# Routing eight sequences at a time, and expert dispatch begun in the attention's drain, in a gated attention and expert kernel

**Profiler page.** The page is one execution under the profiler, slowest core; times in us unless marked ns, Lnnn a source line. Parts: engine busy times, 40 slices in busy tenths (PEclk is TensorE's granted clock), DMA queues, the critical chain, the costliest instruction groups (busy, mean ns, idle before and its releaser), DMA issues. The chain is left out here.

```text
span 1710.0 us, 50836 instructions
## 1 busy us (share of the span) xinstructions
PE 1462.1 (86%) x16928; PEld 1215.9 (71%) x16928; DVE 1418.6 (83%) x3262; ACT 1174.2 (69%) x2289; POOL 979.9 (57%) x1478
## 2 busy tenths in 40 slices
PE   3899999999999999999999999995498888888881
PEld 3677777777777777777777777773498888888880
DVE  3789999999999989999899998986677877777853
ACT  3777878778787787877878778775365555555540
POOL 3565666666666666666666666652115555555556
PEclk9999999999999999999999999997599999999995
DMA  3135321221212212122121221210258888788876
GB/s 99 51 95 159 113 94 63 73 80 61 92 61 73 80 61 92 61 74 80 61 92 61 74 79 61 92 39 32 59 164 259 264 267 267 246 270 260 269 226 215
DMA packets 137543, 210.47 MB, mean 123 GB/s; under 512 B 16624, under 2 KB 69872, under 8 KB 137456
## 3 DMA queue, kind: packets, MB, share of 16 engines
q1 hardware_dynamic: 106736, 142.29, 26.4%
q0 software_dynamic: 12288, 33.57, 6.6%
q10 hardware_dynamic: 18432, 33.56, 5.4%
HBM read 125.47 MB, written 83.89 MB: 122 GB/s over the span
## 5 line engine op out<-in xcount | busy, mean ns | idle before, releaser
L597 DVE TRANSPOSE_TENSOR_REDUCE part_max<-ST 128x16 f32<-128x512 f32 x512 | 320.9, 683 | 22.8 <-PE ST L843 22.3
L425 ACT ACTIVATE probs_t<-ST 128x512 f32<-128x512 f32 x512 | 264.2, 604 | 20.6 <-PE ST L858 17.2
L1204 POOL DMA_INDIRECT first<-eo_d,code x128 | 133.3, 1041 | 195.3 <-DVE xr L1316 94.1
L870 PE MATMUL PO<-probs_t,v_aug 128*32 128x128 f32 x4096 | 167.5, 280 | 51.0 <-ACT probs_t L425 38.3
L870 PEld LDWEIGHTS PO<-probs_t,v_aug 128*32 128x32 f32 x4096 | 97.0, 109 | 105.5 <-ACT probs_t L425 80.4
L1327 PE MATMUL GU<-we_hi,s_hi 128*128 128x256 f32 x512 | 156.6, 306 | 0.0
L336 POOL TENSOR_TENSOR k_rot<-k_cos,k_sin 128x256 f32<-128x256 f32 x64 | 46.8, 732 | 173.6 <-DVE k_sin L635 173.6
L1328 PE MATMUL GU<-we_hi,s_lo 128*128 128x256 f32 x512 | 145.9, 285 | 0.0
L1329 PE MATMUL GU<-we_lo,s_hi 128*128 128x256 f32 x512 | 145.8, 285 | 0.0
L1204 POOL DMA_INDIRECT second<-eo_d,code x128 | 121.7, 951 | 41.4 <-issue 36.5
L1327 PE MATMUL EO<-we_hi,h_hi 128*128 128x256 f32 x256 | 79.4, 310 | 62.2 <-ACT h_hi L1219 36.9
(11 more groups left out here) (155 smaller groups left out, 5725.3 us busy)
## 6 DMA issues: line engine op xcount, KB each, us to landing
eo_d<-eo ACTq DMA_DIRECT2D x128, 256.0 KB
x_in_sb<-x SPq DMA_DIRECT2D x64, 256.0 KB, 2.8
c_in_sb<-ctx_t SPq DMA_DIRECT2D x64, 256.0 KB, 2.9
xr_sb<-x SPq DMA_DIRECT2D x64, 256.0 KB, 4.1
x_d<-x SPq DMA_DIRECT2D x64, 256.0 KB, 4.2
xn_d<-xn SPq DMA_DIRECT2D x64, 256.0 KB, 4.3
raw<-xn_d SPq DMA_DIRECT2D x64, 256.0 KB
xr<-x_d SPq DMA_DIRECT2D x64, 256.0 KB
```

The lines of the kernel that those rows point to most:

```text
L425: act.activation(probs_t[:, b, i].rearrange("p j q -> p (j q)"), ST[i][:], ACT.Exp) \
L597: dve.tensor_reduce(part_max[:, i, 0], ST[i][:].rearrange("p (c l) -> p c l", l=32), AX_X, ALU.max, apply_transpose=True).then_inc(M["part ...
L870: last = pe.matmul(PO[32 * j:32 * j + 32, i * SEQ:(i + 1) * SEQ], v_aug[:, n.par, b, head], probs_t[:, b, i, j], start=True, stop=True)
L1204: pool.indirect_dma_start(out=dst[:, n.turn(3)], out_offset=None, in_=D["eo_d"][n.group].rearrange("r e c -> (r e) c"), in_offset=bass.Ind ...
```

**Starting point.**

| | before |
|---|---|
| time, median of 3 runs | 1710.23 us |
| time of the profiled execution | 1711.83 us |
| span of the profiled execution | 1710.0 us |
| TensorE busy | 1462.1 us (86%) |
| VectorE busy | 1418.6 us (83%) |
| ScalarE busy | 1174.2 us (69%) |
| GpSimd busy | 979.9 us (57%) |
| mean granted TensorE clock, of full speed | 0.965 |

**Task.**

```python
x = x + tanh(g_xattn) * xattn(layernorm(x), ctx, ctx, wq, wk, wv, wo_w, wo_b)  # |q - k| <= 64
x = x + tanh(g_ffn) * ffn(layernorm(x), w_router, w_fc, w_gate, w_proj)

# ffn, for each sequence:
p = softmax(x @ w_router)                    # 16 experts
top, experts = top_k(p, 2)
place = rank of the token among those sent to its expert   # first choices first; 16 places an expert
h = silu(x_e @ w_gate[e]) * (x_e @ w_fc[e])
y = sum over the two experts of top * (h @ w_proj[e])[place]
```

**Modification.**

- Routing works on eight sequences at a time instead of four; its operations stand in every fourth step. The scratch tiles double in width, and `same_as` and `mark` share memory that was apart before.
- The attention's loop has four pairs a turn instead of two, and begins after 16 steps as before.
- The expert stage's steps are functions of their own. Steps -14 to -2, with the first loads and the dispatch of eight units, run in steps 63 to 67 of the attention's pipeline (63 is the last pair's own); for this the tiles of the dispatch lie over q, k, v and the probabilities, and its PSUM tiles are two of the score tiles.
- The split of the expert weights is spread over more steps of the drain.
- The expert rows are stored from SyncE's queue and no longer from ScalarE's.
- FETCH goes from 13 to 12 and COLLECT from 15 to 14.
- The band mask is kept once and read four times by broadcast.

```diff
-    def run(eng, step):
+    early = {PAIRS - 1: (-14, -13, -12), PAIRS: (-11, -10, -9, -8), PAIRS + 1: (-7, -6), PAIRS + 2: (-5, -4),
+             PAIRS + 3: (-3, -2)}
+
+    def run(eng, step, dispatch):
 
         for c in range(-4, 12):
             step(Pair(0, c))
-        with eng.Fori(6, PAIRS // 2 - 2) as i:
-            step(Pair(i, 0))
-            step(Pair(i, 1))
+        with eng.Fori(3, PAIRS // 4 - 1) as i:
+            for c in range(4):
+                step(Pair(i, c))
         for c in range(PAIRS - 4, PAIRS + 9):
             step(Pair(0, c))
-
-    def quad(s, lag):
+            for u in early.get(c, ()):
+                dispatch(u)
+
+    def octet(s, lag):
 
         n = s - lag
-        return n if n.par == 1 and n.real else None
+        return n if n.c % 4 == 3 and n.real else None
...
-    def four(a, n):
-
-        return a[:, bass.ds((n - 1).n * 2, 4)]
+    def eight(a, n):
+
+        return a[:, bass.ds((n - 3).n * 2, 8)]
...
+        def dispatch(u):
+            if u == -14:
+                sp.wait_ge(M["rest_done"], 8)
+                sp.wait_ge(M["pv_done"], SEQS * 4)
+                for q in xn2_out:
+                    sp.wait_ge(q, 16 * 8)
+            X["sp"](sp, unit_at(u), on_at(u))
...
-            if s.beyond == -1:
-                weight_heads(0, 3)
             if (s - 1).real:
                 attention_head(s - 1)
+            if s.beyond == 0:
+                weight_heads(6, 8)
...
-            if quad(s, 4):
-                find_first(quad(s, 4))
-                compare(quad(s, 4), 0)
-            if quad(s, 5):
-                expert_of(quad(s, 5), 0)
-                drop_first(quad(s, 5))
+            if octet(s, 4):
+                find_first(octet(s, 4))
+                compare(octet(s, 4), 0)
+            if octet(s, 5):
+                expert_of(octet(s, 5), 0)
+                drop_first(octet(s, 5))
...
-            width = 4 * EXPERTS
+            width = 8 * EXPERTS
             pe.matmul(F2[:, 0:width], before[:], one, start=True, stop=True)
             pe.matmul(F2[:, width:2 * width], ones_b[:], one, start=True, stop=False)
             pe.matmul(F2[:, width:2 * width], before[:], two, start=False, stop=True).then_inc(M["ranks_done"], 1)
...
-    LOAD, PICK, HEAD, REST, DISPATCH, GATE, HIDDEN, OUTPUT, FETCH, COLLECT = -14, -11, -11, -10, -9, 0, 2, 3, 13, 15
+LOAD, PICK, HEAD, REST, DISPATCH, GATE, HIDDEN, OUTPUT, FETCH, COLLECT = -14, -11, -11, -10, -9, 0, 2, 3, 12, 14
...
+    def sp_step(sp, unit, on):
+        n = unit(OUTPUT)
+        if on(OUTPUT):
+            sp.wait_ge(M["eo_copied"], n.n + 1)
+            sp.dma_start(D["eo_d"][n.group][:, n.j * 2:n.j * 2 + 2], eo[n.turn(3)][:]) \
+                .then_inc(eo_out[n.turn(3)], 16)
```

More of the change, by code:

```diff
@@ L65, in n @@
     def n(self):
-        return self.i * 2 + self.c
+        return self.i * 4 + self.c
     @property
@@ L368, in less_peak @@
         def less_peak(n):
-            pool.wait_ge(M["peak_done"], n.half + 1)
-            pool.tensor_tensor(four(scaled, n), four(logits, n), each(peak[:]), ALU.subtract).then_inc(M["less_done"], 1)
+            pool.wait_ge(M["peak_done"], n.oct + 1)
+            pool.tensor_tensor(eight(scaled, n), eight(logits, n), each(peak[:]), ALU.subtract).then_inc(M["less_done"], 1)
         def code_of(n, k):
             same, done, read = (("same1_done", "code1_done", "expert1_done"), ("same2_done", "code2_done", "expert2_done"))[k]
-            pool.wait_ge(M[same], n.half + 1)
-            wait_for(pool, M[read], n.half)
-            pool.tensor_tensor(same_as[:, k], same_as[:, k], every, ALU.mult).then_inc(M[done], 1)
+            pool.wait_ge(M[same], n.oct + 1)
+            wait_for(pool, M[read], n.oct)
+            pool.tensor_tensor(same_as[:], same_as[:], every, ALU.mult).then_inc(M[done], 1)
         def place_of(n):
-            pool.wait_ge(M["ranked_done"], n.half + 1)
-            pool.tensor_tensor(four(T["place"], n), ranked[:, 0], ranked[:, 1], ALU.add).then_inc(M["place_done"], 1)
+            pool.wait_ge(M["ranked_done"], n.oct + 1)
+            pool.tensor_tensor(eight(T["place"], n), ranked[:, 0], ranked[:, 1], ALU.add).then_inc(M["place_done"], 1)
         def route(s):
-            if quad(s, 3):
-                less_peak(quad(s, 3))
-            if quad(s, 5):
[L387 to L391, removed]
+            if octet(s, 3):
+                less_peak(octet(s, 3))
+            if octet(s, 5):
+                code_of(octet(s, 5), 0)
+            if octet(s, 7):
+                code_of(octet(s, 7), 1)
+            if octet(s, 9):
+                place_of(octet(s, 9))
         def step(s):
@@ L407, in step @@
                 context_rest(s + 2)
-        run(pool, step)
+        run(pool, step, lambda u: None)
     @block.scalar
@@ L514, in exp_logits @@
         def exp_logits(n):
-            act.wait_ge(M["less_done"], n.half + 1)
-            act.activation(four(scaled, n), four(scaled, n), ACT.Exp).then_inc(M["exp_done"], 1)
+            act.wait_ge(M["less_done"], n.oct + 1)
+            act.activation(eight(scaled, n), eight(scaled, n), ACT.Exp).then_inc(M["exp_done"], 1)
         def weight_heads(first, end):
@@ L569, in step @@
                 input_head(s + 2)
-        run(act, step)
+        run(act, step, lambda u: X["act"](act, unit_at(u), on_at(u)))
     @block.vector
@@ L583, in _ @@
         dve.tensor_copy(before[:], before_f[:]).then_inc(M["setup_dve"], 1)
-        for j in range(4):
-            dve.tensor_copy(band[:, j], band_f[:]).then_inc(M["setup_dve"], 1)
+        dve.tensor_copy(band[:], band_f[:]).then_inc(M["setup_dve"], 1)
         dve.wait_ge(M["w_split"], 2)
@@ L689, in find_peak @@
             dve.wait_ge(M["logits_done"], (n + 1).n)
-            wait_for(dve, M["less_done"], n.half)
+            wait_for(dve, M["less_done"], n.oct)
             dve.sem_inc(M["dve_passed"], 1)
-            dve.tensor_reduce(peak[:], four(logits, n), AX_X, ALU.max).then_inc(M["peak_done"], 1)
+            dve.tensor_reduce(peak[:], eight(logits, n), AX_X, ALU.max).then_inc(M["peak_done"], 1)
         def find_first(n):
-            dve.wait_ge(M["exp_done"], n.half + 1)
-            dve.tensor_reduce(four(total, n), four(scaled, n), AX_X, ALU.add).then_inc(M["total_done"], 1)
@@ L697, in find_first @@
-            dve.tensor_reduce(four(prob[:, 0], n), four(scaled, n), AX_X, ALU.max).then_inc(M["first_done"], 1)
+            dve.wait_ge(M["exp_done"], n.oct + 1)
+            dve.tensor_reduce(eight(total, n), eight(scaled, n), AX_X, ALU.add).then_inc(M["total_done"], 1)
+            dve.tensor_reduce(eight(prob[:, 0], n), eight(scaled, n), AX_X, ALU.max).then_inc(M["first_done"], 1)
         def expert_of(n, k):
-            dve.wait_ge(M[("code1_done", "code2_done")[k]], n.half + 1)
-            dve.tensor_reduce(four(code[:, k], n), same_as[:, k], AX_X, ALU.max) \
+            dve.wait_ge(M[("code1_done", "code2_done")[k]], n.oct + 1)
@@ L702, in expert_of @@
+            dve.tensor_reduce(eight(code[:, k], n), same_as[:], AX_X, ALU.max) \
                 .then_inc(M[("expert1_done", "expert2_done")[k]], 1)
         def compare(n, k):
-            wait_for(dve, M[("expert1_done", "expert2_done")[k]], n.half)
-            dve.wait_ge(M[("first_done", "second_done")[k]], n.half + 1)
-            dve.tensor_tensor(same_as[:, k], rest[:] if k else four(scaled, n), each(four(prob[:, k], n)), ALU.is_equal)                 .then_inc(M[("same1_done", "same2_done")[k]], 1)
@@ L709, in drop_first @@
-        def drop_first(n):
[L710 to L716, removed]
+            if k:
+                dve.wait_ge(M["expert1_done"], n.oct + 1)
+            else:
+                wait_for(dve, M["expert2_done"], n.oct)
@@ new lines, in compare @@
+            dve.wait_ge(M[("first_done", "second_done")[k]], n.oct + 1)
+            dve.tensor_tensor(same_as[:], rest[:] if k else eight(scaled, n), each(eight(prob[:, k], n)), ALU.is_equal)                 .then_inc(M[("same1_done", "same2_done")[k]], 1)
+        def drop_first(n):
+            dve.wait_ge(M["expert1_done"], n.oct + 1)
+            wait_for(dve, M["rest_done"], n.oct)
+            wait_for(dve, M["ranked_done"], n.oct)
+            dve.tensor_tensor(mark, every, each(eight(code[:, 0], n)), ALU.is_equal).then_inc(M["mark1_done"], 1)
+            dve.wait_ge(M["mark1_done"], n.oct + 1)
+            wait_for(dve, M["same2_done"], n.oct)
+            wait_for(dve, M["second_done"], n.oct)
+            dve.scalar_tensor_tensor(out=rest[:], in0=mark, scalar=-4.0, in1=eight(scaled, n),
@@ L717, in drop_first @@
                                      op0=ALU.mult, op1=ALU.add).then_inc(M["rest_done"], 1)
         def find_second(n):
-            dve.wait_ge(M["rest_done"], n.half + 1)
-            dve.tensor_reduce(four(prob[:, 1], n), rest[:], AX_X, ALU.max).then_inc(M["second_done"], 1)
+            dve.wait_ge(M["rest_done"], n.oct + 1)
```

(252 more changed lines are left out.)

336 lines of the change are left out of this document (87 added, 249 removed).

**Estimate beforehand.** The prediction took VectorE to set the attention loop's pace, with TensorE close behind. Its terms, 23 + 13 + 3 - 2 = 37 us saved, gave 1674 us, with 1655 to 1698 as the range.

**Effect.** The edit cost 2.9% of the run time.

| | before | after |
|---|---|---|
| time, median | 1711.13 us (10 runs, 1707.01 to 1713.92) | 1763.43 us (9 runs, 1751.55 to 1766.94) |
| ratio to before | | 1.0293 (95% interval 1.0269 to 1.0317) |
| span of the profiled execution | 1710.0 us | 1759.8 us |
| mean granted TensorE clock | 0.965 | 0.95 |

The kernel became 2.9% slower. Four marks on the two traces cut the span into stretches: the start of the first and of the last `part_max` (attention), the start of the first and of the last gate (expert stage), and the end. These rows show the first four, before and then after, in the views of one tile's instructions: operation, count, durations in ns, first and last start.

A forecast was written before the change was run, and what follows sets the result against it.

The forecast's parts named there:

- Eight sequences at a time win 1.6 us in four pairs, 23 us in all: Attention loop: routing twice the columns at about 1.2 times the time saves 1.6 us in four pairs, 23 us in 60.
- The handover loses 13 us: Drain to first gate: eight units dispatched early put the gate some 7 us after a drain 1 to 2 us longer; 13 us.
- The tail loses 3 us: End of the expert stage: sums one step sooner let the last gathers end one unit earlier, 3 us.
- Gathers and stores against it, 2 us: Expert stage: earlier sums leave gathers one unit less to land, and stores queue behind SyncE's wait; costs 2 us.
- The strongest way to a slower kernel: Expert stage: VectorE stalls, late SyncE stores, 3 us in each of 16 groups, no loop gain; about 1740 us; slower 0.06.

**Why the prediction was wrong.**

The prediction said 1674 us (1655 to 1698), faster; the kernel took 1763.43 us against 1711.13, 2.9% slower. The main cause is the attention's loop on TensorE: four pairs a turn instead of two. At each of the 11 jumps back TensorE is idle for about 3.6 us, 39.5 us in all, with nothing to wait for but its instructions, and behind that the granted clock is about 0.5 for some 3 us. With the kernel before given only this longer loop on TensorE the time rose from 1717.81 to 1774.99 us on one chip, 57 us or 5.2 us a jump; with the changed kernel's TensorE program written out without the loop the time on that chip was 1704.81 us, 13 us under the kernel before. By that ratio, 0.9918, the change without the stall would stand at about 1697 us, at the slow end of the range: the gains that the sum priced came out at about a third.

**The loop's length had no term in the sum.** The prediction put the loop of four pairs a turn at nothing, without a reason, and priced only what stands in it. This is the step that failed; alone it cost 57 us. The two traces show the mechanism: before, no instruction packets between 320 and 1060 us; after, 87 packets with 1.43 MB, 9 in each turn of 76.4 us and one of them in each gap. In the version without the loop, 73 packets came in the same stretch and no gap was there. So the loading keeps ahead of a straight program, and not of this jump back. The Trainium skill, page "Runtime: NRT & Kernel Launch", section "Instruction fetch mechanics", states a buffer of 128 KiB for TensorE, refilled in blocks of 16 KiB, and that a taken branch to a target outside the current window of two pages stalls until the target is fetched. The trace agrees with the blocks (2.36 MB in 144 packets, 16.4 KB each) and with a stall, here 3.57 us. It differs on the two pages (a page is such a block), and the measurement decides: written out, the program takes 73 packets in 740 us, so 7.0 for the 70.7 us of four pairs, and by that estimate a body of two pairs is about 3.5 blocks, yet its jumps back brought no packet and no gap. What length is still free, between some 3.5 and 7 blocks, no run here shows, nor why the loop took 9 packets a turn where the straight program took 7.

**"Eight sequences at a time win 1.6 us in four pairs, 23 us in all."** The sign was right and the size was not: without the loop's stall four pairs take 70.7 us against 71.3, 0.6 us. (60 pairs at 1.6 us in four are 24 us, not 23.) The saving on VectorE is real (it waits up to 1.36 us for the scores in a half that had no wait), but the prediction put the floor of a half, the time at which the score tile is there, at 8.5 us, from a row of score matmuls that starts at 720.96 and that it took as done at about 721.1. In the half before, the maxima waited for the like row and started 0.34 us behind its start, at 712.56:

```profile
712.22 0.62 PE L843 MATMUL ST<-band_sb,ident_b 64*64 64x256 bf16 x8
```

By that the tile was there at 721.30, 0.28 us before VectorE began and not 0.5, and the floor is 8.74 us. Halves with little routing take 8.75 us both before and after, with VectorE idle or not. So VectorE did not set the pace, though the prediction said so: the halves of 8.75 us were already at the floor, and only the part above it, 0.3 to 0.4 us in two halves of four, was there to win. That the floor is the chain through TensorE and ScalarE was argued from the waits; no run moved it.

**"The handover loses 13 us."** It lost 6.8 (63.4 to 56.6 us). The first gate follows the end of the routing after 4.8 us instead of 22.5, even a little better than the 7 us forecast. But the drain, from the last `part_max` (1171.7 and 1220.9) to the last rank of the routing, grew from 40.9 to 51.8 us where 1 to 2 us were forecast. The ranks before and after:

```profile
L742 DVE TENSOR_REDUCE rank<-ranked x32: 269/270/286, 222.3 to 1212.6; 128x128 f32 x24, 128x8 f32<-128x128 f32 x8
```

```profile
L767 DVE TENSOR_REDUCE rank<-ranked x16: 405/407/420, 255.8 to 1272.7; 128x256 f32 x12, 128x16 f32<-128x256 f32 x4
```

In the trace each pair of dispatches is a round between TensorE, ScalarE and VectorE of about 4 us, and the last routing steps stand behind them in the order of the program. That this is the cause was argued: no run took the dispatches out of the drain, and the wider routing and the spread of the weights' split lie there too.

**"The tail loses 3 us."** It lost 3.1 us (41.6 to 38.5).

**"Gathers and stores against it, 2 us."** The stores cost more than that, and the earlier sums nothing. The gather's wait for the stored rows, which was to grow, did not: 15.1 us before and 12.8 us after, in 340 us of the stage. With the gather and the sum one step later again the kernel took 1.0300 of before, with the change 1.0293, so the earlier sums were no loss. With only the stores put back on ScalarE's queue the ratio was 1.0247, about 8 us less, and the expert stage took 438.6 us, against 449.3 us on the same chip with the stores on SyncE and TensorE's attention written out. How these us arise stays open.

**The strongest way to a slower kernel** was named as stalls in the expert stage, with 1740 us. The kernel did become slower, by more than that and not by that way: the expert stage and the tail together came out 7.4 us longer by the two profiles, and the attention 48.9 us.

**What to carry to other kernels.**

Treat the length of a loop body as a resource of the engine that runs it. A longer body saves turns, but it can come to pay a reload at each jump back, here 5.2 us a jump in the chain that sets the pace. After a body was lengthened, look for instruction packets and for idle time put down to "issue" at its head; if they are there, write the loop out or keep it short. Before pricing work taken off the busiest engine, look for parts of the same loop that already lack that work: their length is the floor, and only what lies above it can be won. A store behind a queue's wait for something else goes out late, here by 0.39 us in the mean; that this alone makes a kernel slower wasn't shown.

**What the hardware showed that was not expected.**

- A TensorE loop of two pairs a turn had no instruction packet from 320 to 1060 us; the same work in four pairs a turn had about 9 packets a turn and a gap of 3.2 to 4.2 us at each of 11 jumps back. Written out in full it had 73 packets in that stretch, against 87, and no gap.
- A gap of 3.6 us was followed by about 3 us at a granted clock of 0.51, so that the score matmuls took 0.44 us instead of 0.29; with 57 us for 11 jumps, 5.2 us each, the stall costs more than its own length.
- Unchanged code of the expert stage took 433.3 us in a profile on one chip and 442.6 us on another, with the medians of the kernel before at 1711.13 and 1717.81 us.
